# Seventh head's outputs split around the inverse-sum transposes, last head in a bank of its own, 17 instead of 31 dummy products

### What is the reference?

```python
x = x + retention(layernorm(x))
# cross attention
q, k, v = heads(xn @ Wq), heads(context @ Wk), heads(context @ Wv)
attn = softmax(q @ k.T * 64 ** -0.5)        # 224 x 750 a head
x = x + merge(attn @ v) @ Wo + bo
# FFN
h = layernorm(layernorm(x)) ...             # gamma, beta
xq = clip(round(h * 127 / max|h|))          # per token
h = gelu(xq @ round(w1) / scales + b1)
hq = clip(round(h * 127 / max|h|))          # per token
x = x + hq @ round(w2) / scales + b2
```

### What was edited?

- `cross_outputs(H - 2)` is cut in two: its six `pt_hi` products come before the eight transposes of the inverse sums, its six `pt_lo` products after them. ScalarE and VectorE take `o_half(6)` and `o_add(6)` later: after the copies to `r_b`, and after `on_norm(1)`. `f_sign(6)` comes before those copies instead of after them.
- Head 7's outputs go to bank 2 instead of bank 7, and no longer wait for `o_add(6)`.
- `keep_clock(17)` instead of `keep_clock(31)`.

```diff
+        def out_bank(h):
+            return 2 if h == H - 1 else 7
...
             def o_half(h):
                 act.wait_ge(o_full, 3 * h + 3)
...
-                act.activation(o_tmp[here, :], P[there, 7, (h % 2) * T:(h % 2 + 1) * T], ACT.Copy).then_inc(o_tmp_done, 1)
+                act.activation(o_tmp[here, :], P[there, out_bank(h), (h % 2) * T:(h % 2 + 1) * T], ACT.Copy).then_inc(o_tmp_done, 1)
...
             for g in range(3):
                 pt_split(H - 1, g)
-            o_half(H - 2)
+            f_sign(6)
             for t in range(NT):
                 act.wait_ge(r_full, t + 1)
                 act.activation(r_b[:, :, t * TT:(t + 1) * TT], P[:, t, 0:KC * TT].rearrange("p (c t) -> p c t", c=KC), ACT.Copy).then_inc(r_done, 1)
-            f_sign(6)
+            o_half(H - 2)
...
-                dve.tensor_tensor(o_f[here, h // 2, :], P[here, 7, (h % 2) * T:(h % 2 + 1) * T], o_tmp[here, :], ALU.add).then_inc(o_sum, 1)
+                dve.tensor_tensor(o_f[here, h // 2, :], P[here, out_bank(h), (h % 2) * T:(h % 2 + 1) * T], o_tmp[here, :], ALU.add).then_inc(o_sum, 1)
...
             for g in range(3):
                 pt_split(H - 1, g)
-            o_add(H - 2)
...
             dve.wait_ge(r_done, NT)
             on_norm(0)
             on_norm(1)
+            o_add(H - 2)
             on_split(0)
             on_split(1)
             o_add(H - 1)
...
-            def cross_outputs(h):
-                if h >= 1:
+            def cross_outputs(h, parts=(0, 1)):
+                if h in range(1, H - 1) and 0 in parts:
                     pe.wait_ge(o_sum, h)
                 o = slice((h % 2) * T, (h % 2 + 1) * T)
-                for n, (pt, made) in enumerate(((pt_hi, pt_hi_done), (pt_lo, pt_lo_done))):
+                for n in parts:
+                    pt, made = ((pt_hi, pt_hi_done), (pt_lo, pt_lo_done))[n]
...
-                        m = pe.matmul(P[:, 7, o], v, pt[:, h % 2, g, (s % 2) * T:(s % 2 + 1) * T], start=n == s == 0, stop=n == 1 and s == NST - 1)
+                        m = pe.matmul(P[:, out_bank(h), o], v, pt[:, h % 2, g, (s % 2) * T:(s % 2 + 1) * T], start=n == s == 0, stop=n == 1 and s == NST - 1)
...
             transposes(H - 1)
-            cross_outputs(H - 2)
+            cross_outputs(H - 2, (0,))
 
             pe.wait_ge(r_exp, 1)
             for t in range(NT):
                 for c in range(KC):
                     m = pe.transpose(P[:, t, c * TT:(c + 1) * TT], r_x[:, t, 2 * c:2 * c + 2, :].rearrange("p h d -> p (h d)"), idn[:TT, :TT])
                 m.then_inc(r_full, 1)
+            cross_outputs(H - 2, (1,))
             cross_outputs(H - 1)
...
-            keep_clock(31)
+            keep_clock(17)
             turned_x(0)
             turned_r(0)
```

### Where does the old version spend its time?

One profiled execution on the slowest core, in us unless ns is written; L12 is line 12 of the kernel. 1 busy time (PEld: TensorE's weight loads), 2 busy tenths in 40 slices (PEclk: granted clock), 3 DMA queues, 4 the chain that ended last, 5 costly groups with the idle time before them and its releaser, 6 DMA issues.

```text
span 204.7 us, 3088 instructions; the slowest of 8 cores (199.6 to 204.7 us)
## 1 busy us (share of the span) xinstructions
PE 180.4 (88%) x1108; PEld 149.9 (73%) x1109; DVE 144.7 (71%) x274; ACT 133.2 (65%) x231; POOL 71.5 (35%) x70
## 2 busy tenths in 40 slices
PE   7879999988889999995981998899998789988993
PEld 7769999756789888763760997799997665455661
DVE  1478699689581687877355159799999887676961
ACT  3354950555966366768457547999987869449730
POOL 1830593456042052450157020000006754229410
PEclk9978999999969999999999589999999999999999
DMA  6999399998976612034796686143250759300002
GB/s 141 234 327 349 129 238 294 247 257 293 328 277 205 205 8 98 0 90 145 223 283 203 230 271 203 42 149 118 99 220 0 172 144 361 120 0 0 0 2 91
DMA packets 11919, 34.76 MB, mean 170 GB/s; under 512 B 1784, under 2 KB 3584, under 8 KB 11904
## 3 DMA queue, kind: packets, MB, share of 16 engines
q1 hardware_dynamic: 11152, 31.95, 51.2%
q10 hardware_dynamic: 752, 2.62, 4.2%
HBM read 34.08 MB, written 0.47 MB: 169 GB/s over the span
## 4 chain that ended last, share of the span: by engine, by line
PE 35%; DVE 18%; ACT 8%; issue 6%; POOL 6%; DMA 6%; SPq 1%; ACTq 0%; POOLq 0%; DVEq 0%
PE psum L68 8%; PE psum L69 7%; PE psum L70 7%; DMA f_raw<-in_w_ffn 6%; PE psum L1314 4%; DVE small L935 3%; PE psum L1406 3%; PE psum L1328 3%; DVE pt_lo L939 2%; ACT f_raw L608 2%; DVE w_lo L772 2%; PE psum L1399 2%; DVE qk_lo L791 1%; DVE qk_sin L806 1%; POOL small L482 1%
## 5 line engine op out<-in xcount | busy, mean ns | idle before, releaser
L454 POOL TENSOR_TENSOR w_lo<-w_raw,w_hi 128x1024 fp32r<-128x1024 f32 (+1 forms) x10 | 25.0, 2505 | 71.2 <-ACT w_hi L549 71.2
L549 ACT ACTIVATE w_hi<-w_raw 128x1024 fp32r<-128x1024 f32 (+2 forms) x24 | 24.3, 1018 | 5.9 <-DMA w_raw<-in_w_split 5.9
L772 DVE TENSOR_TENSOR w_lo<-w_raw,w_hi 128x1024 fp32r<-128x1024 f32 (+1 forms) x14 | 20.2, 1440 | 11.2 <-ACT w_hi L549 11.2
L68 PE MATMUL psum<-xt_hi,w_hi 128*128 128x224 f32 x64 | 18.7, 292 | 2.7 <-DVE v_lo L812 1.3
L608 ACT ACTIVATE f_raw<-f_raw 128x1024 f32<-128x1024 f32 x16 | 16.8, 1052 | 4.9 <-DMA f_raw<-in_w_ffn 4.9
L69 PE MATMUL psum<-xt_lo,w_hi 128*128 128x224 f32 x64 | 18.3, 286 | 0.0
L70 PE MATMUL psum<-xt_hi,w_lo 128*128 128x224 f32 x64 | 18.2, 285 | 0.0
L935 DVE TENSOR_REDUCE small<-psum 112x1 f32<-112x750 f32 x16 | 14.8, 933 | 2.1 <-PE psum L70 2.1
L656 ACT ACTIVATE prob<-psum,small 112x750 f32<-112x750 f32 x16 | 14.2, 887 | 3.1 <-DVE small L935 2.3
L1314 PE MATMUL psum<-idn,prob 112*125 112x112 f32 x96 | 13.5, 283 | 2.8 <-DVE pt_lo L939 1.9
L68 PEld LDWEIGHTS psum<-xt_hi,w_hi 128*128 128x128 f32 x64 | 13.0, 203 | 3.4 <-DVE v_lo L812 2.0
(11 more groups left out here) (198 smaller groups left out, 542.2 us busy)
## 6 DMA issues: line engine op xcount, KB each, us to landing
f_raw<-in_w_ffn SPq DMA_DIRECT2D x23, 512.0 KB, 5.0
w_raw<-in_w_split SPq DMA_DIRECT2D x21, 512.0 KB, 8.4
f_raw<-in_w_ffn ACTq DMA_DIRECT2D x5, 512.0 KB, 4.6
w_raw<-in_w_ffn SPq DMA_DIRECT2D x4, 512.0 KB, 5.9
tab<-in_xpos SPq DMA_DIRECT2D x2, 896.0 KB, 10.0
dmat<-pw_scr SPq DMA_DIRECT2D x1, 784.0 KB, 10.7
w_raw<-in_w_split SPq DMA_DIRECT2D x2, 384.0 KB, 6.1
ctx_raw<-in_ctx_t SPq DMA_DIRECT2D x3, 188.0 KB, 5.1
```

The lines of the kernel that those rows point to most:

```text
L68: pe.matmul(out, l_hi, r_hi, start=start, stop=False)
L454: pool.tensor_tensor(flat(w_lo, n), flat(w_raw, n), raw(flat(w_hi, n)), ALU.subtract).then_inc(w_lo_pool, 1)
L549: act.activation(flat(w_hi, n), flat(w_raw, n), ACT.Copy).then_inc(w_hi_done, 1)
L772: dve.tensor_tensor(flat(w_lo, n), flat(w_raw, n), raw(flat(w_hi, n)), ALU.subtract).then_inc(w_lo_dve, 1)
```

### What were the times without the change?

| | before |
|---|---|
| median of 3 runs (lowest to highest) | 205.65 us (204.06 to 212.82) |
| the profiled execution: its time | 206.6 us |
| its span, slowest core (core 2); all cores | 204.7 us; 199.6 to 204.7 us |
| busy share of TensorE, VectorE, ScalarE, GpSimd | 88%, 71%, 65%, 35% |
| granted TensorE clock, mean of core 2 | 0.965 of full speed |
| chain of work that ended last: TensorE, VectorE, ScalarE, GpSimd, DMA | 35%, 18%, 8%, 6%, 6% |

### What was expected?

The prediction took TensorE's queue of dummy products as the limit where the FFN begins. It summed 205.65 - 2.2 (fewer dummies) + 0.15 (attention's tail) = 203.6 us and took 203.5 us, range 201.8 to 205.6.

### What happened to the run time?

New time over old: 0.9885, so faster.

| | before | after |
|---|---|---|
| median of 20 runs each (lowest to highest) | 206.35 us (204.06 to 216.16) | 204.39 us (201.4 to 217.3) |
| ratio of the times, 95% interval | | 0.9885 [0.9843, 0.9927] |
| span of the profiled execution; all cores | 204.7 us; 199.6 to 204.7 us | 201.5 us; 196.6 to 201.5 us |

The kernel is 1.15% faster, 0.0115 x 206.35 = 2.4 us, with 1.5 to 3.2 us inside the interval. Some executions of either kernel are some per cent longer with a lowered granted clock on some cores; the ratio leaves them out, so it is not the quotient of the two medians, which are over all 20.

What follows compares the result with a forecast made beforehand.

Steps and rivals of the forecast that it cites:

- the attention's tail: Between last exponential and output projection: nearly nothing; the moved 0.37 us addition, against 0.22 us of VectorE slack, costs 0.15 us.
- dummy products that the FFN queued behind: At the FFN's start: 14 fewer dummies let tile 0's transposes start when their input is ready, 2.2 us earlier.
- The forecast's 0.22 us a dummy: TensorE's dummies ahead of the FFN: each costs 6.64 / 30 = 0.22 us, so 14 fewer take away 3.1 us.
- That it reaches the end: In the FFN: the 2.2 us should reach the end, as VectorE idled 2.70 us before the scale row's low part.
- The forecast had seen the sign move: On ScalarE in the attention's tail: the earlier f_sign(6) fills a waiting interval and frees its buffer sooner; no size given.
- The forecast's other statement on the tail: At the output projection: the last head's earlier end is not felt, since the projection's first products keep TensorE busy beyond it.
- The way to the other side: In the gap before the FFN: clock falls to 0.51, hidden products run at half speed, time 208 us; thought unlikely.

### Why was the prediction right, and where a step of it missed?

The forecast was 203.5 us from 205.65, 1.0% faster; measured was 1.15% faster (ratio 0.9885, interval 0.9843 to 0.9927), most of it for the reason given. That the two numbers lie so close is in part luck: one term, the attention's tail, had the wrong sign, and by the stages of the traces both parts together would give some 3 us, where the forecast summed 2.05.

**The main cause: dummy products that the FFN queued behind.** The dummies are the products that TensorE runs only to keep its clock up. The forecast said that the 31 of them ended 2.2 us after the rounded activations of tile 0 were ready, and that with 17 the transposes of those activations would start as soon as their input is there. The time from the activations to the transposes went from 2.2 us to 0.05 or 0.06 us on all eight cores. With 17 dummies alone the kernel took 0.9906 [0.9864, 0.9947] of the time before; an earlier measurement of that kernel, 0.9956 [0.9880, 1.0032], could not tell. With 45 it took 1.0148 [1.0068, 1.0228]. A step of 14 upwards costs 3.0 us, 14 times 0.215; the same step downwards gives only 2.13 us, since the queue is then shorter than the wait for the data. The forecast's 0.22 us a dummy divided the row's 6.64 us by its 30 records, where the kernel ran 31; the true 0.215 us changes nothing, because the input's arrival set the new start. The Trainium skill, TensorE: Matmul & The Clock Gate, section "Wait — 56ns, not 53.3ns?", states 215.7 ns from start to start for 512 columns at full clock; the trace agrees, with (9.89 - 0.38) / 44 = 0.216 us in the row of 45 dummies, each 0.38 us long by itself.

**That it reaches the end** was argued from VectorE's idle 2.70 us ahead of the scale row's low part, behind which tile 1 queues. It does: on seven of the eight cores the stretch from the rounded activations to the second layer shrank from 14.92 to 12.79 us, and the rest of the FFN, to the last store's issue, stayed at 10.79 us. VectorE's idle time moved with it, to 0.57 us with 17 dummies and 5.72 us with 45. Whether the delay travels by VectorE or by TensorE's own products behind the transposes is not shown, as no run separated them: with 17 dummies both start some 2.1 us sooner.

**The attention's tail: the step that missed.** The forecast took the addition of 0.37 us that now stands ahead of the first low part, less 0.22 us in which VectorE had waited, and made it 0.15 us later. It came 0.26 us earlier on cores at full clock (6.06 us after the last exponential instead of 6.32). Those 0.22 us were not free time of VectorE's: they were a wait for ScalarE's high part, which was late because ScalarE's sign of a weight piece (1.15 us) stood ahead of it. The change moved that sign ahead of the copies of the inverse sums. From the end of these copies to the first low part it took 1.35 us before, would have taken 1.50 us by the forecast, and took 1.18 us; with the sign put back behind the copies and the rest of the change kept it took 1.75 to 1.90 us on all eight cores. The other 0.1 us at full clock came from the copies, which end sooner (4.88 instead of 4.98 us after the last exponential). The forecast had seen the sign move, but called it only a filling of idle time.

It also summed from a single core, whose clock was full there. On five of the eight cores before, the granted clock had fallen to 0.50 after TensorE had been idle for 1.37 us at the last exponential (the other three had the same idle time and kept full clock). There six products that stood ahead of the inverse-sum transposes cost 1.25 us, and moving them behind, together with the sign's new place, brought the first low part 1.1 us forward (6.8 instead of 7.9 us): 1.0 us of it by the earlier copies, the rest between them and the low part. Over all traces with the old tail (32 cores) and the new one (24 cores), the rounded activations come a median 18.47 and 17.63 us after the last exponential, with single cores between 16.6 and 20.9 us. How much of it is in the metric is open: the new tail with 31 dummies had a ratio of 1.0003 [0.9945, 1.0060]. By the medians, the two parts together would give some 3 us; 2.4 [1.5, 3.2] were measured. The forecast's other statement on the tail, that the last head's earlier end is not felt, agrees with the traces, though its own bank was not tried alone: from the first low part to the projection's end the quickest core took 6.27 us before and 6.23 us after.

**The way to the other side** was that the clock falls in the gap that fewer dummies leave. It exists, but is rare at 17: of the 24 cores in three traces (the changed kernel once, 17 dummies alone twice) one fell to 0.50 in the hidden products and lost 0.74 us there. On that core the rounded activations were 1.2 us late, behind a weight rounding on GpSimd that had waited for its load, so that TensorE's gap was 1.88 us instead of 0.68. In the trace with the sign put back, also with 17 dummies, one core of eight had the same delay and gap, fell too, and lost 1.15 us; the other seven, with a gap of 0.68 us, did not fall. The forecast's price for this way, 208 instead of 203.5 us, was too high: a fall cost a core 0.74 to 2.5 us in all these traces. Late data is now felt in full: on a core of the kernel with the new tail and 31 dummies the activations were 1.3 us late (5.65 us after the projection's end) and it cost nothing, as the queue was longer still by 0.89 us. Without any dummies all eight cores fell and lost 0.9 to 2.5 us, and the kernel's time can't be told from that before (1.0064 [0.9937, 1.0192]).

### What carries over to other kernels?

Work that only keeps a clock up sits in program order like any other, so it has a right length: up to the moment when the real input is ready. The bracket of the first real instruction behind it tells: no wait named means too long, and of the numbers tried here (0, 17, 31, 45) the one that left a wait for the input of 0.68 us was the best. Check it at both ends, since each one too many costs 0.215 us, and having none cost nearly as much (a median 1.8 us a core) as 31 did (2.1 us). Numbers between 0 and 31 other than 17 were not tried. And read a stage on all cores before pricing it: the granted clock of one core can hide a cost that most of the others pay.

### What did the runs show of the hardware?

The same gap, 1.34 to 1.38 us of idle TensorE at the last exponential, was followed within 3 us by a fall to 0.50 on 26 of 56 cores in seven traces (all but that of the sign put back), and not on the other 30, with the same instructions before it. The Trainium skill, TensorE: Matmul & The Clock Gate, Part 1, says that the activity monitor runs freely and does not start with the kernel, so that the same kernel meets it differently from run to run; these counts agree with that, while no run shows the monitor itself. A gap of 4.45 us ahead of the FFN was followed by a fall on eight cores of eight, one of 1.88 us (17 dummies, late data) on both cores that had it, and one of 0.7 us on none of the 30 other cores with 17 dummies.
